# A tokenizer that works tile by tile with four banks of z, and side work that moves from it to attention

## The chip, the cores and the metric

The kernel runs on one core of a Trainium2 chip. The core has five engines with queues of their own: TensorE (matmuls and transposes, PE in the rows), VectorE (DVE), ScalarE (ACT), GpSimd (POOL) and SyncE (SP, which only issues transfers here). They meet through semaphores. The time is the device time of one execution in microseconds, and the median of several runs is compared.

## The reference

A small network on 64 images of 96 x 96 x 3. Only its first parts matter here.

```
patches = image cut into 36 patches of 768 values
z = layernorm(patches, ln1_g, ln1_b) @ W_proj + b_proj      # 768 -> 256
z = layernorm(z, ln2_g, ln2_b)
h = [cls_tok; cls_token; z] with pos_emb added              # 38 rows of 256 for each image
h = h + linear attention(layernorm(h))                      # Q (K'V) form, width 64
h = h + mixture of 8 experts(layernorm(h))
h = h + mixer(layernorm(h))    # starts with a product with in_proj, ends with norm_w and out_proj
h = h + second mixture with shared experts(layernorm(h))
```

## The kernel before

Three images of 38 rows make a tile of 114 rows (`R`), so there are 22 tiles (`NT`) and 11 pairs (`PAIRS`). The parts of the network run one after the other, with a barrier of all engines between them. `tokenize` is the first, `attend` the second. All matmuls of these two are float32, and TensorE does each as two recorded passes.

**`tokenize`** works on pairs. For pair i+1, VectorE takes the moments of the patches of both halves (`front_normed`), waits for one root of ScalarE over both (`std_of`), inverts it and normalizes both halves. TensorE transposes both (`front_turn`, six transposes a half) into the PSUM tensors `turned`. The transposed parts are scaled by `ln1_g` and `ln1_b` on the way back to SBUF: three of six by VectorE (`turned_low`), three by ScalarE (`turned_high`). TensorE then projects each half (`project`, twelve recorded matmuls and two for the bias) into one of two banks `z`. For pair i, VectorE takes the moments of z of both halves, waits for a second root over both, and normalizes z half by half; GpSimd multiplies by the gain and adds the places (two operations a tile) into `hidden`.

The order on VectorE in one turn is written out by hand:

```
front_normed(i + 1); z_moments(i, 0); z_moments(i, 1)
turned_low(i + 1, 0); split_low(i - 1)
v.wait_ge(z_std_ready, i + 1); reciprocal
z_normalized(i, 0); turned_low(i + 1, 1); z_normalized(i, 1)
```

TensorE does `project(i)` and then `front_turn(i + 1)`; a half's projection waits until that half's bank of z has been normalized (`z_normed_ready`, L380).

Three pieces of side work run in the same loop, nine times each (`SPLITS`). The mixer's weights `in_proj` are loaded in chunks of 512 KB (`tk_raw`), cast by ScalarE to their high part (`w_hi`, L254), and subtracted by VectorE for the low part (`w_lo`, L330). The next chunk's load waits for the subtraction. `expert_rows` in HBM is cleared from a tile of zeros, 1 MB a turn, from ScalarE's queue. Outside the loop ScalarE loads the rows that make `gain`, `shift` and `place` (15 small transfers, `partition_broadcast` among them) and the 2 MB `out_proj`, and at the end scales this into `w_out` with 16 activations. Patches come two tiles at a time from SP's queue, each when its buffer has been normalized.

**`attend`** works on pairs too: VectorE's moments and normalization, transposes, one copy back by ScalarE (`front_turned`), the products for Q, K and V, scores, masking by VectorE, context, and the output product, which VectorE adds to `hidden`. In the kernel before its SyncE only loads four small weights at the start, and GpSimd only builds the mask `same`, for which VectorE waits before it begins. ScalarE's order in a turn is `front_turned(i+1)`, two context copies, `front_std(i+2)`, `front_qkv(i+1)`.

Of the kernel before, what the change touches and what calls it, by code (L numbers as in the profile page):

```python
# [4 lines left out]
F32 = mybir.dt.float32  # L5
# [8 lines left out]
PATCHES = 36  # L14
# [114 lines left out]
def tokenize(nc, space, io, hidden, to_clear, w_hi, w_lo, w_out, ident, ones_row, eps, spare):  # L129
# [3 lines left out]
    with ExitStack() as stack:  # L133
# [3 lines left out]
        patches = sb("tk_patches", [R, 2, PD])  # L137
# [9 lines left out]
        stats = sb("tk_stats", [R, 2, 2, 6])  # L147
        z_stats = sb("tk_z_stats", [R, 2, 2, 6])
# [3 lines left out]
        mv2 = sb("tk_mv2", [R, 2, 2])  # L152
        std2 = sb("tk_std2", [R, 2])
        rstd2 = sb("tk_rstd2", [R, 2])
        z_normed = sb("tk_z_normed", [R, 2, E])
        z_gained = sb("tk_z_gained", [R, 2, E])
        SPLITS = PAIRS - 2
        COLS = (FM_TILES * 128 + DTL) // SPLITS
        assert COLS * SPLITS == FM_TILES * 128 + DTL
        zeros = sb("tk_zeros", [128, to_clear.shape[0] // (128 * SPLITS) * E])  # L160
        raw = sb("tk_raw", [128, KE, COLS])
# [3 lines left out]
        z = [space.ps(stack, f"tk_z{i}", [128, 512]) for i in range(2)]  # L165
# [7 lines left out]
        patches_loaded = [space.sem(f"tk_patches_loaded{i}") for i in range(2)]  # L173
# [9 lines left out]
        z_moments_ready = space.sem("tk_z_moments_ready")  # L183
        z_std_ready = space.sem("tk_z_std_ready")
        gained_ready = space.sem("tk_gained_ready")
        zeros_ready = space.sem("tk_zeros_ready")
        cleared = space.sem("tk_cleared")
        raw_loaded = space.sem("tk_raw_loaded")
        out_loaded = space.sem("tk_out_loaded")
        high_done = space.sem("tk_high_done")  # L190
        low_done = space.sem("tk_low_done")
# [4 lines left out]
        @block.sync  # L196
        def _(sp):
            def load_patches(i):
                for half in range(2):

                    sp.wait_ge(normed_ready, 2 * i + half + 1)
                    sp.dma_start(patches[:, half, :], io["patches"][2 * i + half]).then_inc(patches_loaded[half], 16)

            load_patches(0)
            load_patches(1)
            with sp.Fori(0, SPLITS) as c:
                load_patches(c + 2)

                sp.wait_ge(low_done, c + 1)
                sp.dma_start(raw[:, :, :], io["in_proj"].rearrange("(k p) (c n) -> c p k n", p=128, n=COLS)[c]).then_inc(raw_loaded, 16)  # L210

        @block.scalar
        def _(act):
            act.wait_ge(ident_ready, 3)
            act.dma_start(proj[:, :, :], io["proj"].rearrange("(k p) n -> p k n", p=128)).then_inc(const_loaded, 16)
            act.dma_start(ln1_g[:, :], io["ln1_g"]).then_inc(const_loaded, 16)
            act.dma_start(ln1_b[:, :], io["ln1_b"]).then_inc(const_loaded, 16)
            act.dma_start(proj_bias[:, :], io["proj_bias"]).then_inc(const_loaded, 16)
            act.wait_ge(const_loaded, all_const)

            def std_of(i, mv, std, count):

                act.wait_ge((moments_ready, z_moments_ready)[count], 2 * i + 2)
                act.activation(std[:, :], mv[:, :, 1], ACT.Sqrt, bias=eps[:, :]).then_inc((std_ready, z_std_ready)[count], 1)

            def turned_high(i):
                for half in range(2):

                    act.wait_ge(turned_ready, 2 * i + half + 1)
                    for k in range(KP // 2, KP):  # L230
                        ins = act.activation(normedT[:, half, k, :], turned[half][:, 1, (k - KP // 2) * R:(k - KP // 2 + 1) * R],
                                             ACT.Identity, bias=ln1_b[:, k:k + 1], scale=ln1_g[:, k:k + 1])
                    ins.then_inc(normedT_by_act, 1)
# [2189 lines left out]
```

## Time and profile before

| what | value |
|---|---|
| median of 3 runs | 1972.32 us (1967.32 to 1973.48) |
| profiled execution | 1970.26 us, of which its span 1968.5 |
| granted TensorE clock, mean over the span | 0.886 |
| TensorE, VectorE, ScalarE, GpSimd busy over the span | 1665.2, 1350.6, 847.0, 451.3 us |
| tokenizer's loop (31 to 158 us): TensorE busy, granted clock, DMA share | 101.67 of 127, 0.80, 0.45 |
| between tokenizer and attention (158 to 166): TensorE busy | 0.00 of 8 |
| attention (166 to 231): TensorE busy, granted clock, DMA share | 64.35 of 65, 0.91, 0.00 |

The busy time is that in which an engine's instructions run; a busy TensorE may still run at the lower of its two clock levels (a granted clock of 1.00 is 2.4 GHz, 0.50 is 1.2 GHz). DMA share is the mean busy share of the 16 DMA engines. The chip's clock level is part of the record, so a mean of 0.80 is a mixture of stretches at both levels.

### The profile page before, as it was taken

The page shows a single profiled execution, that of the slowest core. Times are in us where ns is not written, and L with a number is a line of the kernel's source. Part 1 is how long each engine was busy: PE and PEld are TensorE (multiplying, and loading weights), DVE is VectorE, ACT ScalarE, POOL GpSimd, SP SyncE. Part 2 cuts the span into 40 slices and gives each one's busy share as a digit, 9 for nine tenths or more (in the row PEclk, how much of TensorE's full clock was granted, in tenths as well). Part 3 has the DMA queues.
Part 4 walks back from the last instruction along what each step waited for, and adds up shares of the span by engine and source line. Part 5 has one row for each costly group of instructions (what it writes and reads, how often), then busy time and mean ns, then how long its engine had stood idle before and what let it go on. Part 6 is the DMA issues. An engine that isn't in the chain of part 4 may idle for free. (4 is left out here: it accounts for less than half of the span.)

```text
span 1968.5 us, 37765 instructions
## 1 busy us (share of the span) xinstructions
PE 1665.2 (85%) x11654; PEld 1444.0 (73%) x11654; DVE 1350.6 (69%) x3606; ACT 847.0 (43%) x2165; POOL 451.3 (23%) x611
## 2 busy tenths in 40 slices
PE   5888856999994799998998998989995369996998
PEld 3556646999993677867867867867774358886998
DVE  4774565666663778878878778788763557764787
ACT  2233325444441656647537547556551343331111
POOL 1221023343332211201202202202000335552343
PEclk8887856999997888998989989989986569998999
DMA  5540122332312110211211201201103223332222
GB/s 170 193 153 6 61 86 88 115 97 93 123 47 50 35 41 25 44 30 32 48 26 32 52 22 33 55 15 40 41 15 105 74 74 112 109 90 58 65 72 59
DMA packets 122925, 132.04 MB, mean 67 GB/s; under 512 B 56484, under 2 KB 103680, under 8 KB 121660
## 3 DMA queue, kind: packets, MB, share of 16 engines
q1 hardware_dynamic: 88516, 59.11, 10.9%
q0 software_dynamic: 23168, 51.22, 9.1%
q10 hardware_dynamic: 11170, 20.85, 3.1%
q8 instruction: 34, 0.56, 0.1%
q14 instruction: 37, 0.30, 0.1%
HBM read 81.75 MB, written 40.18 MB: 62 GB/s over the span
## 5 line engine op out<-in xcount | busy, mean ns | idle before, releaser
L1771 DVE SCALAR_TENSOR_TENSOR mx_xs<-mx_padded,mx_taps,mx_xs 128x228 f32<-128x228 f32 x594 | 233.6, 452 | 21.4 <-ACT mx_xs L1620 18.7
L1273 PE MATMUL x_ps_up<-x_rowsT_hi,x_up_hi 128*128 128x256 f32 (+1 forms) x668 | 195.4, 293 | 10.3 <-issue 5.4
L1273 PE MATMUL x_ps_up<-x_rowsT_lo,x_up_hi 128*128 128x256 f32 (+1 forms) x668 | 190.7, 286 | 0.0
L1273 PE MATMUL x_ps_up<-x_rowsT_hi,x_up_lo 128*128 128x256 f32 (+1 forms) x668 | 190.3, 285 | 0.0
L1961 PE MATMUL mx_ps_out<-w_out,mx_zs 128*114 128x256 f32 x704 | 175.9, 393 | 3.8 <-DVE mx_zs L1845 3.8
L1952 PE MATMUL mx_ps_fm<-mx_att_block,mx_vals 114*64 114x114 f32 x1408 | 166.1, 391 | 10.7 <-DVE mx_vals L1831 10.2
L1961 PEld LDWEIGHTS mx_ps_out<-w_out,mx_zs 128*114 128x114 f32 x704 | 119.5, 180 | 56.3 <-issue 27.9
L1284 PE MATMUL x_ps_down<-x_down_hi,x_inner_hi 128*128 128x256 f32 (+1 forms) x518 | 153.3, 296 | 4.5 <-DVE x_inner_lo L1227 2.8
L1557 POOL TENSOR_TENSOR mx_mark<-mx_mark 1x1 f32<-1x1 f32 x11 | 2.4, 214 | 658.2 <-DVE mx_index L1667 577.2
L1646 ACT ACTIVATE mx_y<-mx_zs 128x456 f32<-128x456 f32 x88 | 50.2, 581 | 233.0 <-DVE mx_zs L1845 233.0
L1186 ACT ACTIVATE x_act_out<-x_ps_up,x_up_bias 128x256 f32<-128x256 f32 x184 | 87.7, 477 | 144.4 <-PE x_ps_up L1273 144.4
L1952 PEld LDWEIGHTS mx_ps_fm<-mx_att_block,mx_vals 114*64 114x64 f32 x1408 | 114.7, 159 | 46.0 <-issue 17.0
L1284 PE MATMUL x_ps_down<-x_down_hi,x_inner_lo 128*128 128x256 f32 (+1 forms) x518 | 146.6, 283 | 0.0
L1284 PE MATMUL x_ps_down<-x_down_lo,x_inner_hi 128*128 128x256 f32 (+1 forms) x518 | 146.6, 283 | 0.0
L1273 PEld LDWEIGHTS x_ps_up<-x_rowsT_hi,x_up_hi 128*128 128x128 f32 (+1 forms) x668 | 126.5, 189 | 19.7 <-issue 12.3
L1273 PEld LDWEIGHTS x_ps_up<-x_rowsT_hi,x_up_lo 128*128 128x128 f32 (+1 forms) x668 | 126.7, 190 | 0.0
L1273 PEld LDWEIGHTS x_ps_up<-x_rowsT_lo,x_up_hi 128*128 128x128 f32 (+1 forms) x668 | 126.6, 189 | 0.0
L1921 PE MATMUL mx_ps_fm<-mx_normedT_hi,w_hi 128*128 128x228 f32 x396 | 114.8, 290 | 2.1 <-ACT mx_xs L1620 1.9
L1921 PE MATMUL mx_ps_fm<-mx_normedT_lo,w_hi 128*128 128x228 f32 x396 | 109.8, 277 | 0.0
L1921 PE MATMUL mx_ps_fm<-mx_normedT_hi,w_lo 128*128 128x228 f32 x396 | 109.7, 277 | 0.0
L1134 POOL DMA_INDIRECT x_rows<-normed_rows,x_index x100 | 101.1, 1011 | 25.0 <-issue 25.0
L1284 PEld LDWEIGHTS x_ps_down<-x_down_hi,x_inner_hi 128*128 128x128 f32 (+1 forms) x518 | 99.0, 191 | 10.0 <-DVE x_inner_lo L1227 9.0
(340 smaller groups left out, 4851.4 us busy)
## 6 DMA issues: line engine op xcount, KB each, us to landing
expert_rows<-x_result SPq DMA_DIRECT2D x48, 256.0 KB, 2.3
expert_rows<-tk_zeros ACTq DMA_DIRECT2D x9, 1024.0 KB
mx_att_block<-mx_att SPq DMA_DIRECT2D x198, 45.1 KB
tk_patches<-in_patches SPq DMA_DIRECT2D x22, 342.0 KB
x_up_raw<-in_w_in POOLq DMA_DIRECT2D x7, 1024.0 KB
x_down_raw<-in_w_out POOLq DMA_DIRECT2D x7, 1024.0 KB
normed_rows<-r_normed_half SPq DMA_DIRECT2D x22, 228.0 KB
lam_rows<-mx_level_parts SPq DMA_DIRECT2D x22, 228.0 KB
```

Of the source, the lines that this page charges most:

```text
L1134: pool.indirect_dma_start(rows[:, s, :], None, normed_rows, bass.IndirectOffsetOnAxis(ap=index[:, s:s + 1], axis=0)).then_inc(rows_loaded, 16)
L1186: act.activation(act_out[:, r, :], ps_up[m % BANKS][:, 0:JOB], ACT.Gelu, bias=up_bias[:, e, m:m + 1]).then_inc(act_done, 1)
L1273: ins = pe.matmul(out, wt[p][:, u, k, m * 128:m * 128 + w], xt[:, k, :], start=(k == 0 and c == 0), stop=(k == KE - 1 and c == 2))
L1284: ins = pe.matmul(ps_down[s][:, 0:E], xt[0:w, m, s * 128:(s + 1) * 128], wt[p][0:w, m, :], start=(m == 0 and c == 0), stop=(m == KD - 1 an ...
L1557: pool.tensor_tensor(mark[:, 1:2], mark[:, 0:1], mark[:, 0:1], ALU.add).then_inc(marked, 1)
L1646: act.activation(y[:, g % 2], zs[:, 2 * g:2 * g + 2, :], ACT.Square).then_inc(squares_ready, 1)
L1771: v.scalar_tensor_tensor(dst, padded[:, n % RING, :, c:c + SEQ], taps[:, n, c:c + 1], dst, ALU.mult, ALU.add).then_inc(conv_step if c < TA ...
L1921: ins = pe.matmul(out, w[:, k, tile * 128:(tile + 1) * 128], x[:, k, :], start=(k == 0 and c == 0), stop=(k == KE - 1 and c == 2))
L1952: ins = pe.matmul(ps_fm[g % 2][low * HD:(low + 1) * HD, m * G2 + h * R:m * G2 + (h + 1) * R], vals[:, g % 2, h, n, :], att_block[:, g % 2, ...
L1961: ins = pe.matmul(ps_out[h][0:R, 0:E], zs[:, m, h * R:(h + 1) * R], w_out[:, m, :], start=(m == 0), stop=(m == Z_TILES - 1))
```

## The change

**Tiles instead of pairs in `tokenize`.** All engines go through tiles. TensorE transposes tile t+1 and then projects tile t. `z` has four banks (`RING`), so `project(t)` waits for the normalization of tile t-4, and patches have four buffers, three tiles ahead (`LEAD`). One root serves two things: column 0 of `mv` is z of tile t-1, column 1 the patches of tile t+3. Of six transposed parts VectorE scales two (`LOW`) and ScalarE four. The loop body holds four tiles and runs four times; what is left is written out behind it. In front of the first root ScalarE does a root of its own (`warm`), which brings the table load forward.

**Other queues.** SP issues the first four patch loads at once, then the fifteen loads for gain, shift and place, then the patches of tiles 4 to 21, then `norm` and `out_proj`. ScalarE loads only the first constants. It makes `w_out` in the last five tiles, three or four activations in each, behind the root.

**Side work to `attend`.** Nine chunks of `in_proj` have a place each in `at_raw`. SP loads a chunk when the one before it has landed, and issues a clearing of 1 MB behind each. ScalarE casts a chunk at the end of each of its nine turns, and GpSimd subtracts (`w_lo`). SP waits for all clearing before it leaves the part. GpSimd clears the zeros before it builds the mask.

```
-        z = [space.ps(stack, f"tk_z{i}", [128, 512]) for i in range(2)]
+        z = [space.ps(stack, f"tk_z{i}", [128, 512]) for i in range(RING)]
...
 # SyncE, tokenize
+            for t in range(RING):
+                load_patches(t, t)
+            sp.wait_ge(gain_cleared, 2)
+            for s in range(SPT):
+                ... five loads into gain, shift and place
+            with sp.Fori(0, NT // RING - 1) as k:
+                for j in range(RING):
+                    sp.wait_ge(normed_ready, RING * k + j + 1)
+                    load_patches(RING * k + RING + j, j)
...
+            sp.dma_start(norm[:, :], io["norm_w"]).then_inc(out_loaded, 16)
+            sp.dma_start(raw_out[:, :, :], io["out_proj"]...).then_inc(out_loaded, 16)
...
 # ScalarE, tokenize
+            act.activation(warm[:, :], eps[:, :], ACT.Sqrt)
+            def roots(n, a, b):
+                act.wait_ge(moments_ready, n)
+                act.activation(std[:, a:b], mv[:, a:b, 1], ACT.Sqrt, bias=eps[:, :]).then_inc(std_ready, 1)
...
+            with act.Fori(0, LOOPS) as k:
+                for j in range(RING):
+                    turned_high(RING * k + j + 2, j % 2)
+                    roots(RING * k + j + 5, 0, 2)
...
 # VectorE, tokenize (start)
+            for t in range(LEAD):
+                front_moments(1, t).then_inc(moments_ready, 1)
+                if t == LEAD - 1:
+                    v.wait_ge(const_loaded, all_const)
+                    turned_low(0, 0)
+                inverse(t + 1, 1, 2)
+                front_normed(t, t % 2)
+            front_moments(1, LEAD).then_inc(moments_ready, 1)
+            turned_low(1, 1)
...
 # VectorE, tokenize (loop)
+                for j in range(RING):
+                    t = RING * k + j + 1
+                    z_moments(t - 1, j)
+                    front_moments(k + 2, j).then_inc(moments_ready, 1)
+                    turned_low(t + 1, j % 2)
+                    inverse(t + 4, 0, 2)
+                    z_normalized(t - 1, j, j % 2)
+                    front_normed(j, j % 2)
...
 # TensorE, tokenize
+                for j in range(RING):
+                    t = RING * k + j + 1
+                    turn_tile(t + 1, j % 2)
+                    project(t, 1 - j % 2, (j + 1) % RING)
...
 # attend, SyncE
+            sp.wait_ge(zeros_ready, 1)
+            with sp.Fori(0, SPLITS) as c:
+                sp.wait_ge(raw_loaded, 16 * c + 16)
+                sp.dma_start(raw[:, bass.ds(c, 1), :, :], io["in_proj"]...[c]).then_inc(raw_loaded, 16)
+                sp.dma_start(to_clear[0:whole]...[c], zeros[:, :]).then_inc(cleared, 16)
...
+            sp.wait_ge(cleared, 16 * (SPLITS + 1))
 # attend, GpSimd
+            pool.sem_inc(raw_loaded, 16)
+            pool.memset(zeros[:, :], 0.0).then_inc(zeros_ready, 1)
             pool.memset(same[:, :], scale).then_inc(same_step, 1)
...
+            with pool.Fori(0, SPLITS) as c:
+                pool.wait_ge(high_done, c + 1)
+                part = bass.ds(c * COLS, COLS)
+                pool.tensor_tensor(w_lo[:, :, part], raw[:, bass.ds(c, 1), :, :], w_hi[:, :, part].bitcast(F32), ALU.subtract)
 # attend, ScalarE
-            with act.Fori(0, PAIRS - 2) as i:
+            with act.Fori(0, SPLITS) as i:
                 turn(i, 2)
+                act.wait_ge(raw_loaded, 16 * i + 32)
+                act.copy(w_hi[:, :, bass.ds(i * COLS, COLS)], raw[:, bass.ds(i, 1), :, :]).then_inc(high_done, 1)
```

## Rows read from the trace of the kernel before

**Rows 1.** Three turns: span, busy us (instructions) by engine, PEclk, DMA share, GB/s.

```profile
98.60:136.10 37.50, 30.33 (x121) 21.12 (x120) 26.74 (x82) 10.96 (x27) 8.52 (x13) 0.82 0.50 181
```

**Rows 2.** Timeline, TensorE: start, us, line, operation, out<-in, count [idle before].

```profile
109.63 5.43 PE L382 MATMUL tk_z<-tk_proj,tk_normedT 128*114 128x256 f32 x12 [2.39 <-DVE tk_z_normed L94]
...
127.84 2.85 PE L382 MATMUL tk_z<-tk_proj,tk_normedT 128*114 128x256 f32 x12
...
130.62 0.68 PE L383 MATMUL tk_z<-tk_proj_bias,ones_row 1*114 1x256 f32 x2
...
131.23 1.39 PE L370 MATMUL tk_turned<-ident,tk_normed 114*128 114x114 f32 x12
```

**Rows 3.** Timeline, VectorE and ScalarE over the same and the next turn.

```profile
131.34 0.43 DVE L64 BATCH_NORM_STATS2 tk_z_stats<-tk_z 114x6 f32<-114x256 f32 x1 [2.33 <-PE tk_z L383]
...
132.07 1.00 DVE L312 TENSOR_SCALAR tk_normedT<-tk_turned,tk_ln_g,tk_ln_b 128x114 f32<-128x114 f32 x3
132.22 1.10 ACT L231 ACTIVATE tk_normedT<-tk_turned,tk_ln_b,tk_ln_g 128x114 f32<-128x114 f32 x3
...
134.32 0.54 DVE L94 TENSOR_SCALAR tk_z_normed<-tk_z,tk_mv,tk_rstd 114x256 f32<-114x256 f32 x1
...
136.15 1.01 DVE L64 BATCH_NORM_STATS2 tk_stats<-tk_patches 114x6 f32<-114x384 f32 x2
...
138.57 0.29 ACT L224 ACTIVATE tk_std<-tk_mv,eps 114x2 f32<-114x2 f32 x1 [4.24 <-DVE tk_mv L66]
...
139.10 1.27 DVE L94 TENSOR_SCALAR tk_normed<-tk_patches,tk_mv,tk_rstd 114x768 f32<-114x768 f32 x2
```

**Rows 4.** Timeline, start of the tokenizer: the first patches and the added rows.

```profile
9.43 1.02 DVE L64 BATCH_NORM_STATS2 tk_stats<-tk_patches 114x6 f32<-114x384 f32 x2 [2.44 <-DMA tk_patches<-in_patches]
...
17.81 1.02 DVE L64 BATCH_NORM_STATS2 tk_stats<-tk_patches 114x6 f32<-114x384 f32 x2 [0.82 <-DMA tk_patches<-in_patches]
...
20.24 1.02 DVE L64 BATCH_NORM_STATS2 tk_stats<-tk_patches 114x6 f32<-114x384 f32 x2 [1.17 <-DMA tk_patches<-in_patches]
...
26.58 0.72 POOL L285 TENSOR_TENSOR tk_place<-tk_place,tk_shift 114x256 f32<-114x256 f32 x1 [22.60 <-DMA tk_place<-in_outer_cls]
```

**Rows 5.** Timeline, end of the tokenizer.

```profile
156.97 0.43 DVE L64 BATCH_NORM_STATS2 tk_z_stats<-tk_z 114x6 f32<-114x256 f32 x1 [2.74 <-PE tk_z L383]
...
161.31 0.72 POOL L294 TENSOR_TENSOR hidden<-tk_z_gained,tk_place 114x256 f32 x1 [0.20 <-POOL tk_z_gained L292]
```

**Rows 6.** Attention's timeline, then two groups by line (busy, mean ns).

```profile
166.06 1.02 PE L545 MATMUL at_ps_turned<-ident,at_normed 114*128 114x114 f32 x4 [9.12 <-DMA at_wo<-in_woT]
...
197.12 0.60 ACT L511 COPY at_normedT<-at_ps_turned 128x228 f32<-128x228 f32 x2 [1.34 <-PE at_ps_turned L545]
...
199.07 0.74 DVE L94 TENSOR_SCALAR at_normed<-hidden,at_mv,at_rstd 114x256 f32 x2
...
202.46 0.60 ACT L511 COPY at_normedT<-at_ps_turned 128x228 f32<-128x228 f32 x2 [1.34 <-PE at_ps_turned L545]
...
L254 ACT CAST w_hi<-tk_raw 128x1024 f32 x9 | 9.4, 1045 | 5.2 <-DMA tk_raw<-in_in_proj 5.2
...
L283 POOL MEMSET tk_zeros<- 128x2048 f32 x1 | 1.8, 1794 | 0.0
```

**Rows 7.** Subtractions on GpSimd beside VectorE: routing's timeline, and a group by line.

```profile
268.17 1.46 POOL L1030 TENSOR_TENSOR x_down_lo<-r_down_raw,x_down_hi 128x256 fp32r<-128x256 f32 x2
...
268.23 1.54 DVE L94 TENSOR_SCALAR r_normed_half<-hidden,r_mv,r_rstd 114x256 f32 x2 [0.27 <-DMA normed_rows<-r_normed_half]
...
L1023 POOL TENSOR_TENSOR x_up_lo<-x_up_raw,x_up_hi 128x2048 fp32r<-128x2048 f32 x7 | 32.4, 4630 | 0.1
```

**Rows 8.** Queues from 95 to 107 us: packets, MB, share of 16 engines.

```profile
q1 hardware_dynamic: 509, 1.22, 29.5%
q10 hardware_dynamic: 144, 1.05, 22.9%
```

**Rows 9.** Window at the start of routing, columns as in group 1.

```profile
240.00:250.00 10.00, 5.49 (x26) 4.53 (x26) 4.49 (x24) 2.00 (x8) 0.00 (x0) 0.50 0.41 144
```

More of the change, by code:

```diff
@@ L221, in std_of @@
[L221 to L233, printed above, removed]
@@ L298, in _ @@
             step = Chain(v, vec_step, spare)
-            def front_normed(i):
-                for half in range(2):
-                    v.wait_ge(patches_loaded[half], 16 * i + 16)
-                    moments(v, step, patches[:, half, :], stats[:, half], mv[:, half, :]).then_inc(moments_ready, 1)
-                v.wait_ge(std_ready, i + 1)
-                step(v.reciprocal(rstd[:, :], std[:, :]))
-                for half in range(2):
-                    normalize(v, normed[:, half, :], patches[:, half, :], mv[:, half, :], rstd[:, half:half + 1]).then_inc(normed_ready, 1)
@@ L309, in turned_low, with front_moments, z_moments @@
-            def turned_low(i, half):
-                v.wait_ge(turned_ready, 2 * i + half + 1)
-                for k in range(KP // 2):
-                    ins = v.tensor_scalar(normedT[:, half, k, :], turned[half][:, 0, k * R:(k + 1) * R],
+            def front_moments(loads, slot):
+                v.wait_ge(patches_loaded[slot], 16 * loads)
+                return moments(v, step, patches[:, slot, :], stats, mv[:, 1, :])
+            def z_moments(t, slot):
+                v.wait_ge(z_ready, t + 1)
+                return moments(v, step, z[slot][0:R, 0:E], z_stats, mv[:, 0, :])
@@ new lines, in _ @@
+            for t in range(RING * LOOPS + 1, NT + 1):
+                front = t + LEAD < NT
+                ins = z_moments(t - 1, (t - 1) % RING)
+                if front:
+                    ins = front_moments((t + LEAD) // RING + 1, (t + LEAD) % RING)
+                ins.then_inc(moments_ready, 1)
+                if t + 1 < NT:
+                    turned_low(t + 1, (t + 1) % 2)
+                inverse(t + 4, 0, 2 if front else 1)
+                z_normalized(t - 1, (t - 1) % RING, (t - 1) % 2)
+                if front:
+                    front_normed((t + LEAD) % RING, (t + LEAD) % 2)
@@ L385, in _, with project @@
+            def project(t, slot, z_slot):
+                pe.wait_ge(normedT_by_act, t + 1)
+                pe.wait_ge(normedT_by_vec, t + 1)
+                pe.wait_ge(z_normed_ready, t + 1)
+                for k in range(KP):
+                    pe.matmul(z[z_slot][0:R, 0:E], normedT[:, slot, k, :], proj[:, k, :], start=(k == 0), stop=False)
+                pe.matmul(z[z_slot][0:R, 0:E], ones_row[:, 0:R], proj_bias[:, :], start=False, stop=True).then_inc(z_ready, 1)
             pe.wait_ge(ident_ready, 3)
-            front_turn(0)
+            turn_tile(0, 0)
@@ L396, in attend @@
+            for t in range(RING * LOOPS + 1, NT):
+                if t + 1 < NT:
+                    turn_tile(t + 1, (t + 1) % 2)
+                project(t, t % 2, t % RING)
+def attend(nc, space, io, hidden, to_clear, w_hi, w_lo, ident, eps, spare):
     D = 64
```

219 lines of the change are left out of this document (93 added, 126 removed).

## The prediction

> **What bounds the kernel now.** I read the stretches first, then one turn of the tokenizer instruction by instruction, then its start and end, then the attention that receives the moved work. In each the reader should look for the wait that ends last.
>
> Three turns of the tokenizer (two tiles each) fill 37.5 us, 12.5 us a turn, and TensorE's granted clock averages 0.82 there, with the 16 DMA engines half used [rows 1]. So neither transfers nor TensorE at full speed is the limit. The turn itself shows what is [rows 2]. At full clock (2.4 GHz) a tile's projection takes 2.78 us (127.84 to 130.62), its bias 0.61 (to 131.23), and six transposes about 0.7 (twelve took 1.39): **4.1 us a tile**, 8.2 a turn. In the row at 109.63 TensorE sat idle 2.39 us until VectorE had normalized z of the first half, and then the same twelve matmuls took 5.43 us, which is the 1.2 GHz level. So a turn is 8.2 us of work, a 2.4 us gap, and 1.5 to 3 us of the low clock after the gap. The gap exists because bank 0 of z is written again by the next projection, and its normalization stands behind the moments of both halves, one root over both, a three-part scaling and the weights' split. TensorE meanwhile has nothing else to do.
>
> **The change, part by part, in the tokenizer.** Everything is counted to the end of the tokenizer, which is now 162.03 (last addition starts at 161.31 and lasts 0.72 [rows 5]).
>
> *Steady state, TensorE.* With four banks, project(t) needs only the normalization of tile t-4, and the transposes of t+1 stand ahead of it, so there is always work. If nothing stalls it, TensorE needs 2.78 + 0.61 + 0.7 = 4.1 us a tile.
>
> *Steady state, VectorE and ScalarE.* Let P be the start of a tile's transposes. VectorE starts on z 0.11 behind P (131.34 against 131.23), z's moments take about 0.65, the patches' statistics 1.01 and an aggregate, an estimated 0.25, and two scalings two thirds of 1.00: P + 2.7. ScalarE starts its scalings at P + 0.99 (132.22 against 131.23); it now has four instead of three, at 1.10 for three some 1.45, so it comes to the root at P + 2.45. From the root's start to the normalization behind its reciprocal it is 0.53 (138.57 to 139.10) [rows 3]. So z is normalized from about P + 3.0, for 0.54 (134.32), and the patches for 0.65 (half of 1.27): P + 4.2. The next z is ready at P + 4.1 + 0.11. VectorE's round and TensorE's are as good as equal; I take **4.1 us**, with 4.05 and 4.4 as ends. The moved subtraction leaves VectorE, and the moved cast (1.05 us [rows 6]) leaves ScalarE. The sixteen output-weight copies stay on ScalarE, three or four a tile behind its root, where some 1.5 us of every 4.1 are free. Their load now goes out behind the last patches and is asked for about two tiles later; late by about a microsecond, it is hidden by the 2.4 us that a tile's scaling is early. I cost it at nothing, 2 us at most.
>
> *GpSimd.* It starts on z as VectorE starts on the patches. The trace shows what meets there: at 268.17 two subtractions of GpSimd ran for 1.46 us, and VectorE's two normalizations, started at 268.23, took 1.54 instead of the 0.74 of 199.07 [rows 6, 7]. One waits for the other. In the new order VectorE's is already running, GpSimd is late, and it has 2.4 us to spare; nothing is added.
>
> *The start.* All patches of 114 rows come slowly: tiles 2 and 3 landed 2.43 us apart (17.81, 20.24) though little else moved [rows 4], 144 GB/s. Tile 1 landed at 9.43, beside the projection's weights. With four loads issued at once I expect tiles 2 and 3 at 11.9 and 14.3. The order on VectorE then gives: statistics of tile 2 to 13.2, scaling of tile 0 to 13.9, projection of tile 0 from **13.9**. It runs at the low level like the row at 109.63 (5.4 us), then turns and projections bring TensorE to project(2) at about 24.1. Meanwhile the fifteen small row loads have moved to SP's queue, between tile 3 and tile 4. In the kernel before they were issued behind tiles 2 and 3 too, and the addition that waits for them started at 26.58, six microseconds after tile 3 had landed [rows 4]. So tile 4 lands at about 14.3 + 5 (6.3 less what the 2 MB load beside them cost, my choice) + 2.4 = 22 to 23.5, and as VectorE's statistics of tile 4 stand ahead of the scaling that project(2) needs (1.26 + 0.66), project(2) starts at 24.1 to 25.4. I take **25.0**. Later tiles come every 2.4 us against the 4.1 they are used in, so this stall comes once. The root's table load, 1.3 us before, is now done while patches are under way.
>
> The Trainium skill says the same of the small rate: "DMA: Bandwidth & Descriptors", section on why a DMA increments its semaphore by 16, has a transfer use the largest number of engines up to 16 that divides both of its outer sizes, which is 6 for 114 partitions and 16 for 128. The trace agrees (144 GB/s here, about 380 for the clearing below). By that rule the moved clears and weights, with 128 partitions, spread over all engines, and my sum for attention is the same.
>
> *The end.* Project(21) starts at 25.0 + 19 x 4.1 = 102.9 and its bias is done 3.4 later, 106.3. In the kernel before it was 5.06 us from z's last statistics (156.97) to the last addition's end at 162.03 [rows 5], with two tiles behind one another; one tile alone saves one normalization (0.46) and two GpSimd operations, about 3.5 us in all. Tokenizer's end: **109.8**, against 162.03: **-52.2 us**.
>
> **The change in attention.** A turn takes 5.34 us (197.12 to 202.46) and is TensorE's, which is busy throughout (the table of the profile before). *ScalarE*: the cast of 1.05 us goes in front of the copy at 197.12, ahead of which it sat idle 1.34 us [rows 6]. It fits by 0.3 us. If the cover were gone, 1.05 x 9 = 9.4 us. *GpSimd's subtraction* over 1024 elements: 4.63 us for 2048 [rows 7], half and a little, 2.4 us. It would run from about 196.9 to 199.3, and VectorE's normalizations start at 199.07; blocked as at 268.23 they are 0.3 us late. Behind them stands the addition to the stream, which waited for TensorE anyway, and TensorE's next transposes at about 202. Nothing is added; were VectorE held for a whole subtraction each turn, the excess over its slack of some 1.6 us would be 0.8 x 9 = 7 us.
>
> A rule of the Trainium skill speaks against this part: "SBUF — State Buffer", section on its two separate sides, lets VectorE's two-port operations and GpSimd's lock each other out for whole instructions. The rows above show it. By the rule without my timing, each turn could lose up to 2.4 us; by the rows' order it loses 0.3 and hides it.
>
> *The queue.* Per turn SP loads 0.5 MB and writes 1 MB of zeros. Before, the ScalarE queue moved 1.05 MB in 22.9% of 12 us (2.75 us of all engines), SP's 1.22 MB in 29.5% (3.5) [rows 8]. A chunk and its zeros are thus 2.75 + 1.5 = 4.3 us, and a load waits for the one before it to land while the zeros run. That is below 5.34, all nine chunks have their own place, and the first is wanted only after the first turn. Nothing is added. *The entry*: the clearing of the zeros, 1.79 us [rows 6], now stands on GpSimd ahead of the mask for which VectorE waits. TensorE began at 166.06 on its weights' landing, with VectorE's first half ready a little earlier, so something between 1 and 1.8 is added: **+1.4 us**.
>
> **Sum.** 1970.3 (the profiled execution's time, 1.8 above its span) - 52.2 + 1.4 = 1919.5. That execution lies 2.1 us under the median of 1972.3, so against the median the forecast is **1921 us**.
>
> **Rivals.** *(a) The rounds are longer than 4.1 us.* Either the chain VectorE-ScalarE-VectorE, which is within 0.1 of TensorE's time, is slower, or small gaps keep the clock falling. For: the clock of 0.82 in rows 1 comes with gaps of only 2.4 us, and the Trainium skill ("TensorE: Matmul & The Clock Gate", section on the HAM clock gate) describes such falling back. Against: no gap is left in the new order. With 4.9 us a tile, 20 x 0.8 = +16: 1937. *(b) Attention pays for its new work*, by ScalarE's 0.3 us margin or the blocking of VectorE: 1 to 1.5 us a turn, +9 to +14: about 1932. *(c) One queue is too slow for load and zeros*, which ends on the other side. At 240 to 250 us traffic ran steadily at only 144 GB/s [rows 9]; at that rate a chunk takes 1.57 MB / 144 = 10.9 us, ScalarE waits every turn, attention grows by 9 x 5.6 = 50 us, and the whole gain is gone: 1972 or a little above. It decides from 11 us a chunk; harmless below about 5.9. Against it: that traffic had 114 partitions, and rows 8 show the same two transfers at 345 to 380 GB/s. *(d) The change doesn't remove the waits, since patches set the pace*: 2.43 us a tile against 4.1 speaks against it; with the low rate shared it would be 5 us a tile, the same time as (a).
>
> **Numbers.** Forecast 0.72; (a) with (d) 0.14; (b) 0.10; (c) 0.04. The forecast's own span is 1913 (4.05 us rounds, start at 24.1, no delay of attention, a run 4 us under the median) to 1930 (4.4 us rounds, a late tile 4). The range given is 1912 to 1937 and takes in (b) and (a). A difference under 0.3% (6 us) can't be told from none in this kernel; slower than that only (c) beyond its point, 0.01, and same 0.02.
>
> **What would show it.** In the new profile: TensorE's granted clock near 1.0 from about 25 us on, and tiles 4.1 us apart; a wait of VectorE for patches near 20 us and none later; tokenizer over at 110; attention turns of 5.3 us with nine casts before the copies and no wait on the weights' load; VectorE normalizations a little longer in attention; everything behind unchanged but shifted by 51 us. I would be wrong if VectorE waited for ScalarE's roots every tile, or if the attention's turns grew.

## The result, and the profile after

The changed kernel takes 1919.73 us (median of 4 runs, 1914.75 to 1920.69) against 1969.82 for the kernel before in the same measurement (4 runs, 1964.53 to 1973.48). The ratio is 0.9737, with a 95% interval of 0.9716 to 0.9758: 50.1 us less. The forecast was 1921.

The profiled execution took 1914.75 us with a span of 1913.1, which is 5 us under its own median. I give a second profile of the unaltered kernel (e1, span 1917.1, near the median) where that matters. Four numbers split the span of 1968.5 before:

| | before | after | e1 |
|---|---|---|---|
| end of the tokenizer's last addition | 162.03 | 108.90 | 109.31 |
| from there to routing's first statistics | 69.8 | 69.7 | 72.6 |
| from there to the end of the span | 1736.6 | 1734.5 | 1735.2 |
| granted clock in 66 us of attention | 0.89 | 0.94 | 0.89 |

The clock's 66 us begin at 163.0 before, 111.6 after and 112.1 in e1, which is 2.6 to 3.1 us ahead of attention's first matmul.

So the gain is the tokenizer's, 53 us. Attention costs nothing in one profile and 2.8 us in the other; what differs between these two is only how long TensorE stays at the low level there. What stands behind it is 1.4 to 2.1 us shorter than before; no run here looks into why.

The window of the tokenizer's steady part after, in the columns of [rows 1]:

```profile
31.00:103.00 72.00, 71.76 (x363) 52.28 (x362) 61.36 (x209) 34.40 (x104) 32.84 (x38) 1.00 0.30 94
```

TensorE is busy 71.76 of 72 us at full clock, where [rows 1] had 81% busy at 0.82. One tile of it, engines mixed, answering to [rows 2, 3]:

```profile
57.49 0.68 PE L377 MATMUL tk_z<-tk_proj_bias,ones_row 1*114 1x256 f32 x2
...
58.10 0.81 PE L365 MATMUL tk_turned<-ident,tk_normed 114*128 114x114 f32 x6
...
58.21 0.43 DVE L64 BATCH_NORM_STATS2 tk_z_stats<-tk_z 114x6 f32<-114x256 f32 x1 [0.20 <-PE tk_z L377]
...
58.74 2.76 PE L376 MATMUL tk_z<-tk_proj,tk_normedT 128*114 128x256 f32 x12
...
60.28 0.30 ACT L228 ACTIVATE tk_std<-tk_mv,eps 114x2 f32<-114x2 f32 x1
60.62 0.17 DVE L309 RECIPROCAL tk_rstd<-tk_std 114x2 f32<-114x2 f32 x1
60.82 0.55 DVE L94 TENSOR_SCALAR tk_z_normed<-tk_z,tk_mv,tk_rstd 114x256 f32<-114x256 f32 x1
61.28 0.67 DVE L94 TENSOR_SCALAR tk_normed<-tk_patches,tk_mv,tk_rstd 114x768 f32<-114x768 f32 x1
...
61.43 0.68 PE L377 MATMUL tk_z<-tk_proj_bias,ones_row 1*114 1x256 f32 x2
61.44 1.09 POOL L282 TENSOR_TENSOR tk_z_gained<-tk_z_normed,tk_gain 114x256 f32<-114x256 f32 x1 [1.95 <-DVE tk_z_normed L94]
```

Bias to bias is 3.94 us: 0.61 to the transposes, 0.64 to the projection, 2.69 to the next bias. VectorE goes round in the same time and waits for another engine only once, 0.20 us, ahead of z. The start, answering to [rows 4]:

```profile
16.33 1.46 ACT L234 ACTIVATE tk_normedT<-tk_turned,tk_ln_b,tk_ln_g 128x114 f32<-128x114 f32 x4 [5.57 <-DMA tk_proj_bias<-in_proj_bias]
16.33 0.70 DVE L302 TENSOR_SCALAR tk_normedT<-tk_turned,tk_ln_g,tk_ln_b 128x114 f32<-128x114 f32 x2 [2.95 <-DMA tk_proj_bias<-in_proj_bias]
...
17.89 4.20 PE L376 MATMUL tk_z<-tk_proj,tk_normedT 128*114 128x256 f32 x12 [4.75 <-ACT tk_normedT L234]
21.71 0.72 POOL L275 TENSOR_TENSOR tk_place<-tk_place,tk_shift 114x256 f32<-114x256 f32 x1 [19.45 <-DMA tk_place<-in_outer_cls]
...
23.28 2.76 PE L376 MATMUL tk_z<-tk_proj,tk_normedT 128*114 128x256 f32 x12
23.84 1.02 DVE L64 BATCH_NORM_STATS2 tk_stats<-tk_patches 114x6 f32<-114x384 f32 x2 [0.44 <-DMA tk_patches<-in_patches]
...
27.22 2.76 PE L376 MATMUL tk_z<-tk_proj,tk_normedT 128*114 128x256 f32 x12
```

A constant's load, not patches, held the first projection until 17.89. From there TensorE ran without a gap, and the third began at 27.22. And attention, answering to [rows 5, 6]:

```profile
108.18 0.72 POOL L284 TENSOR_TENSOR hidden<-tk_z_gained,tk_place 114x256 f32 x1 [0.20 <-POOL tk_z_gained L282]
109.28 1.80 POOL L471 MEMSET at_zeros<- 128x2048 f32 x1 [0.38 <-POOLq L133]
...
114.27 1.00 PE L575 MATMUL at_ps_turned<-ident,at_normed 114*128 114x114 f32 x4 [8.88 <-DVE at_normed L94]
...
141.91 1.05 ACT L565 CAST w_hi<-at_raw  x1
143.35 0.60 ACT L538 COPY at_normedT<-at_ps_turned 128x228 f32<-128x228 f32 x2 [0.39 <-PE at_ps_turned L575]
...
143.22 2.35 POOL L484 TENSOR_TENSOR w_lo<-at_raw,w_hi  x1 [3.09 <-ACT w_hi L565]
```

The first transposes come 5.37 us behind the tokenizer's end (114.27 less 108.90), against 4.03 before (166.06 less 162.03): +1.34. The cast lies in ScalarE's idle time, which it cuts from 1.34 to 0.39 us [rows 6]. A turn is 5.44 us (the same copy a turn earlier started at 137.91) against 5.34.

### The profile page after: what moved, and what is told of

It reads as the page before. It is cut to its first block and busy times, and to the rows that moved or that the text cites. A ratio compares the mean times of both kernels' runs of the same rounds, so it can differ in the third digit from the quotient of the medians.

```text
span 1913.1 us, 37763 instructions
## 1 busy us (share of the span) xinstructions
PE 1635.5 (85%) x11654; PEld 1425.3 (75%) x11654; DVE 1335.0 (70%) x3579; ACT 855.0 (45%) x2192; POOL 468.3 (24%) x620
## 5 line engine op out<-in xcount | busy, mean ns | idle before, releaser
L1982 PE MATMUL mx_ps_fm<-mx_att_block,mx_vals 114*64 114x114 f32 x1408 | 166.0, 391 | 10.7 <-DVE mx_vals L1861 10.2
```

The lines of the kernel that those rows point to most:

```text
L1982: ins = pe.matmul(ps_fm[g % 2][low * HD:(low + 1) * HD, m * G2 + h * R:m * G2 + (h + 1) * R], vals[:, g % 2, h, n, :], att_block[:, g % 2, ...
```

## The experiments

Theory: the order on TensorE (transposes of the next tile first, then the projection) fills the gap that [rows 2] show, and the clock follows. Rivals: the four banks do it; the side work on VectorE and ScalarE was what made the gap; the shared root or the 2-and-4 division of the scaling carries part. The runs take these apart. Ratios are to the kernel before, with 95% intervals.

**e1, nothing changed.**

> The changed kernel once more, unaltered, to learn how steady its stages are. All theories: within 0.3% of 1920 us; the stage ends (tokenizer 108.9, routing's first statistics 178.6 us in the profile after) repeated within 1 us, while the rest of the span may move by some microseconds.

1919.34 us (1918.83 to 1920.04), 0.9749 [0.9728, 0.9770]. Kernels of the same code differ by half a microsecond in the median. Its tokenizer ended at 109.31, as expected within 1 us; routing's first statistics came at 181.9 instead of 178.6, which is 3.3 us off and was not expected.

**e2, the old tokenizer by pairs, without the side work, which goes to attention as in the change.**

```diff
 (tokenizer before)
-                if split:
-                    split_low(i - 1)
...
-                    act.copy(w_hi[:, :, bass.ds((i - 1) * COLS, COLS)], raw[:, :, :]).then_inc(high_done, 1)
```

> The old tokenizer by pairs, with two banks and two roots, but with the weights' split and the clearing moved to attention as in the change. Theory 1 (the gain is the order of TensorE's work, transposes of one tile between the projections of others): only the 1.2 us subtraction leaves the chain in front of z's normalization, the idle gap stays, and 10 to 18 us are gained, 1955 us. Theory 2 (the gain comes from freeing VectorE, ScalarE and the queues of side work): 35 us or more, 1935 or below.

1942.2 us (1936.03 to 1942.72), 0.9854 [0.9827, 0.9880]; the tokenizer ended at 137.34. 28 of the 50 us come from this part alone, more than the one side expected and less than the other. The projections of TensorE in it (start, duration, what it waited for):

```profile
73.38 2.82 PE L350 MATMUL tk_z<-tk_proj,tk_normedT 128*114 128x256 f32 x12 [1.26 <-DVE tk_z_normed L94]
...
82.77 4.50 PE L350 MATMUL tk_z<-tk_proj,tk_normedT 128*114 128x256 f32 x12 [1.26 <-DVE tk_z_normed L94]
```

The gap of 2.39 us in [rows 2] is down to 1.26 and not gone, and only every other projection behind it is slow. A turn of two tiles is 10.2 us (two turns from 73.38 to 93.86) where it was 12.5. So about half of the gap went with the side work (VectorE's subtraction, 1.2 us, stood in front of z's normalization). That the other half belongs to the pair order is argued from the list of VectorE's work, not tested by itself.

**e3, the order of the two functions on TensorE exchanged, four banks and all else kept.**

```diff
-                    turn_tile(t + 1, j % 2)
                     project(t, 1 - j % 2, (j + 1) % RING)
+                    turn_tile(t + 1, j % 2)
```

> The changed kernel, but TensorE does the projection of tile t ahead of the transposes of tile t+1. Four banks, shared roots and moved side work stay. Theory 1 (order): project(t+1) then waits for the scaling behind its own transposes, a gap of about 1.6 us a tile at least, with part of each tile at the low clock: 5.5 to 7 us a tile instead of 3.94, 30 to 60 us more, 1950 to 1980. Theory 3 (the four banks are what removed the wait): no more than 5 us.

1977.91 us (1976.81 to 1979.95), 1.0045 [1.0026, 1.0065]: slower than the kernel before. Two of its projections:

```profile
62.91 4.47 PE L376 MATMUL tk_z<-tk_proj,tk_normedT 128*114 128x256 f32 x12 [1.55 <-ACT tk_normedT L234]
70.28 2.85 PE L376 MATMUL tk_z<-tk_proj,tk_normedT 128*114 128x256 f32 x12 [1.55 <-ACT tk_normedT L234]
```

Now every tile waits 1.55 us for its scaling, and two of three projections run near the low level (mean clock 0.83 from 31 to 150 us). A tile takes 6.9 us on average (three from 62.91 to 83.45) instead of 3.94. Inside the tiled tokenizer the order is thus worth 58 us. That isn't what it gained over the kernel before: e2, which also projects first but by pairs, and has its side work moved too, is 36 us faster than e3.

The wait is another one, too. In the kernel before, the projection behind the last transposes of [rows 2] began here:

```profile
135.01 4.33 PE L382 MATMUL tk_z<-tk_proj,tk_normedT 128*114 128x256 f32 x12 [2.39 <-DVE tk_z_normed L94]
```

Its scalings were done at 133.07 and 133.32, and z's normalization at 134.86 [rows 3]. So of the gap of 2.39 us (132.62 to 135.01) the last 1.5 were z's, and the rest would have been left as a wait for the scaling (an estimate from these rows). Transposes ahead of the projection remove both. Pairs with four banks, or pairs with the transposes first, were not run, so what tiles and order are worth apart from each other stays open.

**e4, two banks instead of four.**

```diff
-                    project(t, 1 - j % 2, (j + 1) % RING)
+                    project(t, 1 - j % 2, 1 - j % 2)
```

> The changed kernel with two banks of z instead of four; everything else stays. Project(t) then waits for the normalization of tile t-2. Theory 1 (order): that normalization ends about 3.5 us behind the start of the transposes of t, and project(t) starts 4.6 behind them, so nothing waits: 1920 us, tiles 3.94 us apart. Theory 3 (banks): the old wait returns, 1 to 2 us a tile and the low clock with it, 1940 to 1965.

1920.95 us (1920.46 to 1922.45), 0.9755 [0.9734, 0.9776]. Its tiles are also 3.94 us apart in the steady part, and its tokenizer ended 2.4 us later than e1's. Half of that is the start: the whole first projection ran at the low level (5.43 us), and the third began at 28.99 instead of 27.79. The other half is a wait for a bank, once, where ScalarE is late with out_proj:

```profile
93.50 2.82 PE L376 MATMUL tk_z<-tk_proj,tk_normedT 128*114 128x256 f32 x12 [1.30 <-DVE tk_z_normed L94]
```

In the changed kernel TensorE waits 0.24 us at this place (90.67). So two more banks are worth nothing in the steady part and some 1.2 us at that one delay, which the medians (1.6 us above e1) don't separate from chance.

**e5, scaling divided 3 and 3 instead of 2 and 4.**

```diff
-        LOW = 2
+        LOW = 3
```

> The changed kernel with the old sharing of the scaling: three parts by VectorE, three by ScalarE, instead of two and four. In the profile after, VectorE idles 0.2 us in a round of 3.94 and its reciprocal starts right behind ScalarE's root. Theory (VectorE's and TensorE's rounds are as good as equal): VectorE's round grows by 0.33 us, 0.13 more than its idle time, so a tile takes 4.05 to 4.1 us and the tokenizer ends 2 to 3 us later, near 111.5. Rival (VectorE has slack enough): the same end as before within 0.5 us.

1920.62 us (1919.07 to 1920.95), 0.9740 [0.9724, 0.9756]; tokenizer's end 109.81, 0.5 behind e1, as the rival had it. VectorE's busy time from 31 to 103 us rose from 61.36 to 66.11 us, and a tile still takes 3.94. So the division doesn't matter, and VectorE had more slack than its one wait of 0.20 us lets see.

**e6, a root and a reciprocal of its own for z and for the patches.**

```diff
-                    inverse(t + 4, 0, 2)
+                    inverse(2 * RING * k + 2 * j + 5, 0, 1)
                     z_normalized(t - 1, j, j % 2)
+                    inverse(2 * RING * k + 2 * j + 6, 1, 2)
                     front_normed(j, j % 2)
 (ScalarE)
+                    roots(2 * RING * k + 2 * j + 5, 0, 1)
                     turned_high(RING * k + j + 2, j % 2)
-                    roots(RING * k + j + 5, 0, 2)
+                    roots(2 * RING * k + 2 * j + 6, 1, 2)
```

So z's root also moves ahead of ScalarE's four scalings.

> The changed kernel with a root and a reciprocal of its own for z and for the patches, as before the change. Theory (rounds nearly equal): one more reciprocal (0.19 us) on VectorE and one more root (0.2 to 0.3) on ScalarE take the 0.2 us of slack and a little more: 4.0 to 4.2 us a tile, tokenizer's end 1 to 5 us later. Rival (sharing is worth nothing, since z's root is now early): no change within 0.5 us.

1951.61 us (1945.28 to 1952.89), 0.9889 [0.9867, 0.9911]: 32 us above e1, far beyond either expectation. The tokenizer explains only 5.8 of it (end at 115.09). There VectorE's two normalizations are no longer neighbours, and who waits for whom turns round:

```profile
60.01 0.72 POOL L286 TENSOR_TENSOR tk_z_gained<-tk_z_normed,tk_gain 114x256 f32<-114x256 f32 x1 [2.49 <-DVE tk_z_normed L94]
60.04 1.11 DVE L94 TENSOR_SCALAR tk_normed<-tk_patches,tk_mv,tk_rstd 114x768 f32<-114x768 f32 x1
```

In the changed kernel VectorE begins the patches first (61.28, 0.67 us) and GpSimd, which has time, takes 1.09 instead of 0.72. Here GpSimd is first, and VectorE, which has none, takes 1.11 instead of 0.67. VectorE is now busy 93% (67.11 of 72 us) and a tile takes 4.18 us (59.38 to 63.56). The other 26 us or so arise in the mixer, 700 us later, in code that nobody touched. From the waits of e6, and its instruction queue:

```profile
DVE mx_dt_now L1792 <- issue: 29.1, 9, 3.4
...
q14 instruction: 82, 0.67, 0.1%
```

Nine times VectorE stood still for some 3.2 us at the first instruction of a turn of the mixer's loop, without waiting for any semaphore. The changed kernel has no such row and 37 packets on that queue, and so has the kernel before. Test e11 follows this up.

**e7, the new tokenizer by tiles, with the side work left inside it.** Its zeros are half as large and written in two halves, because of the larger patch buffers.

```diff
                     turned_high(RING * k + j + 2, j % 2)
                     roots(RING * k + j + 5, 0, 2)
+                    if j % 2:
+                        side(2 * k + j // 2)
```

> The new tile order, but with the side work back in the tokenizer: in every second tile ScalarE casts a chunk, VectorE subtracts, and the ScalarE queue clears 1 MB (in two halves, for want of SBUF); attention as before the change. Theory 1 (order first, and VectorE is the next limit): VectorE's rounds grow by 1.2 us in every second tile, so two tiles take 8.6 to 9.2 us instead of 7.9, tokenizer's end at 115 to 122, attention 1 us shorter: 1926 to 1932. Theory 2 (moving the side work is the main thing): 1940 or more.

1936.7 us (1936.12 to 1937.59), 0.9824 [0.9808, 0.9841]; tokenizer's end 128.02. It lies between the two expectations. In the waits, one stands out: ScalarE for out_proj, whose load is now issued at 95.2 behind the last part of in_proj, and TensorE behind it:

```profile
ACT tk_normedT L258 <- DMA tk_raw_out<-in_out_proj: 14.9, 1, 14.9
...
PE tk_z L419 <- ACT tk_normedT L258: 12.4, 1, 12.4
```

**e8, every 1 MB of zeros in attention written a second time, to another place in memory.** This adds traffic that the reference doesn't need.

```diff
+                sp.dma_start(extra.rearrange("(c p s) e -> c p (s e)", p=128, c=SPLITS)[c], zeros[:, :]).then_inc(cleared, 16)
```

> The changed kernel with each clearing of 1 MB in attention issued a second time, into another region of HBM. In the profile after a chunk came every 5.55 us on average and a turn takes 5.44. Theory (the queue is at its limit, and only its head start hides it): a chunk now takes 2.7 us more, 8.2, ScalarE waits from the second or third turn on, and attention grows by 9 x 2.8 less a head start of about 5: 18 to 24 us, about 1941. Rival (the queue has room, the 5.5 us are the pace of something else): less than 5 us.

1920.1 us (1915.72 to 1921.84), 0.9743 [0.9727, 0.9759]: nothing lost. SP's queue from 110 to 160 us (packets, MB, share of 16 engines) and the loads of in_proj (the last number is the median time from issue to landing), in the changed kernel and then in e8:

```profile
q1 hardware_dynamic: 4369, 13.20, 81.0%
...
at_raw<-in_in_proj SPq DMA_DIRECT2D x9, 512.0 KB, 6.0
```

```profile
q1 hardware_dynamic: 4973, 18.92, 96.1%
...
at_raw<-in_in_proj SPq DMA_DIRECT2D x8, 512.0 KB, 6.3
```

The queue moved 379 GB/s instead of 264, and a chunk of 2.5 MB was issued every 6.4 us (124.20 to 162.74 in six), where the changed kernel issued one of 1.5 MB every 5.55 us (111.62 to 156.03 in eight). So the queue had room. What sets the pace is the landing, since SP issues a load when the one before it has landed, and that took 6.0 us in the median; all nine chunks have a place of their own, so no buffer has to come free. That both paces are slower than a turn of 5.44 us costs nothing because of a head start: the first chunk is issued 14 us ahead of its cast (111.62, 125.57). In e8 the last one was issued at 162.74 and cast at 169.85, 7.1 us later, against 6.3 to land. ScalarE never waited for it, but with less than 1 us to spare.

**e9, proj and proj_bias loaded on SP's queue behind the first tile's patches.**

```diff
+            load_patches(0, 0)
+            sp.dma_start(proj[:, :, :], io["proj"].rearrange("(k p) n -> p k n", p=128)).then_inc(const_loaded, 16)
+            sp.dma_start(proj_bias[:, :], io["proj_bias"]).then_inc(const_loaded, 16)
+            for t in range(1, RING):
```

> The changed kernel with one thing moved: proj and proj_bias are loaded on SP's queue right behind the first tile's patches instead of on ScalarE's queue. In the changed kernel VectorE and ScalarE first scale tile 0 at 16.3 to 16.8 us, when proj_bias has landed, and the first projection begins at 17.9 to 18.3, the third at 27.2 to 27.8. Theory (the constants' landing sets the start, and behind it the landing of tile 4 at 23.9): the first projection begins by 14.5, the third at 25 to 26, and the time falls by 1.5 to 3 us, to 1916 to 1918. Rival (the move only puts the patches of tiles 1 to 3 behind 0.8 MB of weights, so that the front of the pipeline is late by as much): first projection at 16.5 or later, time 1919 to 1921.

1918.53 us (1913.39 to 1921.08, 5 runs), 0.9729 [0.9714, 0.9744]. The scalings of tile 0 and the first three projections:

```profile
12.08 1.44 ACT L235 ACTIVATE tk_normedT<-tk_turned,tk_ln_b,tk_ln_g 128x114 f32<-128x114 f32 x4
...
14.18 0.66 DVE L303 TENSOR_SCALAR tk_normedT<-tk_turned,tk_ln_g,tk_ln_b 128x114 f32<-128x114 f32 x2
...
15.10 4.87 PE L377 MATMUL tk_z<-tk_proj,tk_normedT 128*114 128x256 f32 x12 [0.55 <-DVE tk_normedT L303]
...
21.15 2.76 PE L377 MATMUL tk_z<-tk_proj,tk_normedT 128*114 128x256 f32 x12
...
25.09 2.76 PE L377 MATMUL tk_z<-tk_proj,tk_normedT 128*114 128x256 f32 x12
```

The first began 3.2 us earlier than in e1 (18.34), though not by 14.5, the third 2.7 earlier, and the tokenizer ended at 106.98, 2.3 earlier. The constants had landed by 12.08, when ScalarE began. What was left is partly the rival's: behind the weights tile 1's patches came at 10.58 instead of 9.46, and the statistics of tiles 1 and 2 stand ahead of VectorE's scaling (14.18). The mechanism is shown in the trace; in the medians 0.8 us is left, which its interval can't tell from nothing.

**e10, as e9, and the loads of 37 position rows made as 36 and 1.**

```diff
-                sp.dma_start(place[first + 1:rest, :], io["positions"]).then_inc(rows_loaded, 16)
+                sp.dma_start(place[first + 1:rest - 1, :], io["positions"][0:PATCHES]).then_inc(rows_loaded, 16)
+                sp.dma_start(place[rest - 1:rest, :], io["positions"][PATCHES:PATCHES + 1]).then_inc(rows_loaded, 16)
```

> As e9, and each sequence's load of 37 position rows is made as one of 36 and one of 1. Theory (a load of 37 rows is moved by few of the engines, and SP's small loads behind it are blocked: gaps of 4.2, 2.6 and 1.5 us in SP's issues, so that tile 4's patches are issued only at 16.6 to 17.1): the gaps shrink, tile 4's patches are issued by 13 and landed by 20, the third projection begins at 23 to 24, and the time is 2 us below e9's, 1914 to 1916. Rival (the gaps come from the number of loads in flight or from the bytes ahead of them, not from the 37 rows): tile 4 lands within 1 us of where e9 has it, and the time is within 1 us of e9's.

1917.72 us (1916.16 to 1922.6, 5 runs), 0.9735 [0.9722, 0.9749]; tokenizer's end 106.42. The half about the 37 rows held: SP issued all row loads without a break and tile 4's patches at 10.94 (e9: 15.60), and no wait for patches was left behind the second tile. The half about time fell: the third projection began at 25.05, as in e9, since by then TensorE itself is the limit: from 15.53 on it runs without a gap, 4.40 us of it in its first projection. The Trainium skill ("DMA: Bandwidth & Descriptors", section on why a DMA increments its semaphore by 16) has a transfer take the largest number of engines, up to 16, that divides the outer sizes of both its sides. By that rule 37 rows get one engine and 36 get twelve. The trace agrees in so far as the breaks in SP's issues are gone (4.2, 2.6 and 1.5 us in the changed kernel); the number of engines isn't shown.

e10 has the lowest median of all versions, 1.6 us under e1, though by the ratio e9 (0.9729) is level with it. Its interval overlaps that of the change: that it is faster is likely from the trace and not shown by the times.

**e11, sixteen instructions that only raise a semaphore nobody waits for, put ahead of VectorE's program.**

```diff
+            for n in range(16):
+                v.sem_inc(pad, 1)
             v.sem_inc(z_normed_ready, RING)
```

> The changed kernel with 16 instructions put ahead of everything else in VectorE's program, each of which only raises a semaphore that nobody waits for. They cost under 1 us while VectorE waits for the first patches. In e6, whose VectorE program was longer by about as many instructions, the tokenizer was only 5.5 us longer, and the mixer 24 us: VectorE stood still for 3.2 us at the first instruction of each of the mixer loop's turns, and the queue that carries VectorE's instructions moved 82 packets instead of 37. Theory (where the loop lies in the program decides whether its code is fetched again in each turn): the same stalls come up here, with some 80 instruction packets, and 1943 to 1950 us. Rival (the stalls belong to what e6 changed, not to the place of the loop, or 16 instructions are not the shift that matters): 37 packets and 1918.5 to 1921 us.

1948.06 us (1942.9 to 1948.25), 0.9874 [0.9859, 0.9890], with the tokenizer's end at 109.90 as ever. VectorE's timeline at one turn of the mixer, then the waits and the instruction queue:

```profile
763.42 0.20 DVE L1789 COPY mx_dt_now<-mx_soft 114x64 f32<-114x64 f32 x1 [3.23 <-issue]
```

```profile
DVE mx_dt_now L1789 <- issue: 29.3, 9, 3.3
...
q14 instruction: 82, 0.67, 0.1%
```

The same nine stalls, the same 82 packets: where the loop lies in VectorE's program costs 28.7 us of the 1948.06 (over e1). The mixer, from its first to its last attention matmul, took 816.9 us instead of 788.9 (changed kernel) and 789.5 (e1). That this queue is VectorE's is inferred from its growing with VectorE's program and stalls. The Trainium skill ("Runtime: NRT & Kernel Launch", section "Instruction fetch mechanics") says that a branch back to code outside the two resident pages has to fetch it again before it goes on; the trace agrees, at 3.2 us a turn. So of e6's 32 us some 6 belong to the two roots and their order, and the rest to its longer program.

**e12, e7 with norm_w and out_proj loaded ahead of the last two tiles' patches.**

```diff
+            sp.dma_start(norm[:, :], io["norm_w"]).then_inc(out_loaded, 16)
+            sp.dma_start(raw_out[:, :, :], io["out_proj"].rearrange("(m p) n -> p m n", p=128)).then_inc(out_loaded, 16)
             for t in range(NT // RING * RING, NT):
                 sp.wait_ge(normed_ready, t - RING + 1)
```

> e7 (tiles, with the side work left in the tokenizer, 1936.7 us) with the loads of norm_w and out_proj issued ahead of the last two tiles' patches and not behind the last part of in_proj. In e7 ScalarE waits 14.9 us for out_proj and TensorE 12.4 us behind it, while the in_proj parts and the clearing fill the queues. Theory (of the 17 us that the side work costs in the tokenizer most is that one wait, and the turns themselves lose some 0.4 us a tile): 1923 to 1928 us. Rival (the side work's own time on ScalarE and VectorE is what costs, and the wait only shows where it is paid): 1933 us or more.

1929.74 us (1929.45 to 1931.44), 0.9793 [0.9778, 0.9808], 7 us below e7 and between the expectations. Two waits of this kernel from 31 to 126 us:

```profile
ACT tk_normedT L258 <- DMA tk_raw_out<-in_out_proj: 7.8, 1, 7.8
DVE tk_stats L64 <- DMA tk_patches<-in_patches: 7.6, 1, 7.6
```

Out_proj came late again, if by half as much, and now the last patches, which stand behind it, did too; TensorE lost 8.3 us there. Two tiles take 8.73 us (61.79 to 70.52) instead of 7.88: 0.43 a tile, about 7 over the sixteen tiles with side work. Side work left in the tokenizer thus costs two things of about equal size, engine time and a late load at the end, where the loads stand beside the in_proj parts and the zeros. Moving it to attention removes both, and attention pays little: from the tokenizer's end to routing's first statistics it takes 70.8 us in e7 and 70.9 in e12 without that work, 72.6 in e1 with it, at about the same clock (0.88, 0.87, 0.89).

Put together, each against the kernel before: side work moved alone 28 us (e2), tiles alone 35 (e7) or 42 (e12), both 51 (e1). The two parts overlap, so neither has a price of its own.

## Why the prediction was right

- *The gap and the clock.* Right, and shown by e3: with the order alone undone a gap and the low level are back, though the gap is now a wait for the scaling and not for z. The four banks, to which I gave half of the reason ("with four banks, project(t) needs only the normalization of tile t-4"), were not needed in the steady part (e4). z of the tile before is normalized while this tile's own projection runs (60.82 to 61.37, beside 58.74 to 61.43), 1.3 us ahead of the next one (62.68), so two banks are enough there.
- *4.1 us a tile.* Measured 3.94. The mis-sized terms are the projection, 2.69 instead of 2.78, and the transposes, 0.64 instead of 0.70. Over 19 tiles that is 3 us too many. I had put VectorE's round as equal to TensorE's; by e5 it is the shorter one.
- *Project(0) at 13.9.* Failed: 17.89. I had proj_bias landing in time without working it out. It is the last of four loads on ScalarE's queue, beside four tiles of patches, and held VectorE and ScalarE until 16.33. e9 shows that it was these constants; it moved proj and proj_bias together, and only the trace names proj_bias as the last. *Project(2) at 25.0* failed with it, by 2.2 us (27.22); e9, where the constants are early, has 25.09. Tile 4's landing, which I took for the limit, was at 23.84, a little behind my range of 22 to 23.5, but it wasn't the limit: TensorE had no gap between 17.89 and 27.22, nor in e10 with tile 4 early. My 24.1 for the path through TensorE was 0.7 short, since the transposes of tile 3 stand ahead of project(2) and I left them out.
- *The tokenizer's end at 109.8.* Measured 108.90 and 109.31, with a start 2.2 us later than forecast and tiles 3 us quicker in all: two errors that cancelled, which is luck. The 3.5 us behind the last bias was right (105.43 to 108.90), though its working, 5.06 less a normalization of 0.46 and two operations of 0.72, gives 3.2.
- *Out_proj's load at no cost.* The wait was 4.9 us and not about one, though TensorE lost only some 0.5 (its biases at 89.01 and 93.44 are 4.43 us apart instead of 3.94). The cover is thinner than I said; e7 and e12 show what is under it, 12.4 and 8.3 us.
- *GpSimd waits for VectorE, at no cost.* Right: 1.09 instead of 0.72 each tile. e6 shows that it depends on the order of the two starts, which I had not named as a risk.
- *Attention.* The entry of +1.4 was +1.34, the subtraction of 2.4 us 2.35, and the cast fitted. The turns grew by 0.1 us each, about 1 in all, where I had nothing. GpSimd's subtraction and VectorE's masking start together (143.22, 143.23), 0.94 behind the last addition instead of 0.84; that one causes the other is argued, not tested.
- *The queue.* The step was mis-sized and its condition not met: I had 4.3 us a chunk, "below 5.34", and it was 5.55, above a turn. 4.3 counts the bytes at the rates of [rows 8] and leaves out the time in which a load only waits for the one before to land. It cost nothing all the same, by the head start of 14 us, which I had not counted. e8 rules out rival (c): even with 1 MB more a chunk nobody waited.
- *The sum.* 1919.5 was meant for an execution like the one profiled before. That is e1's 1918.83 rather than 1914.75: the extra 4 us of the first profile are mostly attention at a clock of 0.94. Within e1 two more misses cancel: attention took 2.8 us more than before, where I had 1.4, and all behind it 1.4 less, where I had nothing.

## What to carry to other kernels

When an engine idles 2 us of 12, look at what stands next in its own program: work that depends on nothing late, put ahead of work that does, was worth 58 us within the tiled tokenizer here, while twice the buffers were worth about 1 us, at a single delay. Side work should go where its engines' idle time lies, and its transfers count as much as its instructions: ask which load is asked for next behind them. And after any edit look at idle time put down to "issue" at a loop's first instruction, in code far from the edit; a comparison of two versions can carry 29 us of it that neither version's idea has to do with.

## What the runs showed that I had not expected

- Sixteen instructions on VectorE that wait for nothing cost 28.7 us of 1919, through the place of a loop 700 us later (e11); its instruction queue then moved 82 packets instead of 37.
- VectorE and GpSimd hold each other up in either direction: 0.67 us became 1.11 on VectorE (e6), or 0.72 became 1.09 on GpSimd (the change), by which of them started first.
- A small constant at the end of one queue landed at 16.3 us beside four loads of patches issued at the same time on another, and by 12.1 when it and the weights stood behind only the first of them (e9).
- The stretch that TensorE spends at the low level at attention's start differs from run to run of the same kernel: mean clock 0.94 and 0.89 over 66 us, 2.9 us in length. Profiles of one execution each can't be compared closer than that.
